# Gated cross-attention in fp32 on one core: where the opening computes its roots, holds its first key projection, transposes the context, and splits a query weight

**Trace summary.** One profiled execution on the slowest core, in us unless ns is written; L12 is line 12 of the kernel. 1 busy time (PEld: TensorE's weight loads), 2 busy tenths in 40 slices (PEclk: granted clock), 3 DMA queues, 4 the chain that ended last, 5 costly groups with the idle time before them and its releaser, 6 DMA issues.

```text
span 1452.1 us, 26102 instructions
## 1 busy us (share of the span) xinstructions
PE 1355.3 (93%) x7600; PEld 1148.6 (79%) x7600; DVE 972.2 (67%) x2403; ACT 853.2 (59%) x2237; POOL 869.8 (60%) x1052
## 2 busy tenths in 40 slices
PE   5899999999999999999999988889999999999736
PEld 5788888888888888888888776678888888888612
DVE  5456565565655665665665667578777787788876
ACT  3565565665666655655656643567777777777500
POOL 6575475575574764764854552577666766766333
PEclk9999999999999999999999999899999999999855
DMA  3010010010010100100110010111111111210001
GB/s 125 8 51 23 1 59 16 4 54 14 26 39 7 36 29 7 51 22 0 51 36 1 24 52 1 37 59 52 52 51 43 51 43 38 64 43 15 8 1 58
DMA packets 27877, 49.01 MB, mean 34 GB/s; under 512 B 4145, under 2 KB 4401, under 8 KB 27826
## 3 DMA queue, kind: packets, MB, share of 16 engines
q1 hardware_dynamic: 27826, 48.38, 10.8%
HBM read 46.27 MB, written 2.10 MB: 33 GB/s over the span
## 4 chain that ended last, share of the span: by engine, by line
PE 79%; DVE 10%; POOL 4%; ACT 4%; issue 3%; DMA 1%; SPq 0%; DVEq 0%; ACTq 0%; POOLq 0%
PE q_bank L294 9%; PE q_bank L296 9%; PE q_bank L295 9%; PE d_bank L294 6%; PE d_bank L296 6%; PE d_bank L295 6%; PE o_bank L294 4%; PE o_bank L296 3%; PE o_bank L295 3%; PE s_bank L1013 3%; PE t_bank L521 3%; PE s_bank L294 3%; PE s_bank L296 2%; PE s_bank L295 2%; PE o_bank L335 2%
## 5 line engine op out<-in xcount | busy, mean ns | idle before, releaser
L461 POOL TENSOR_TENSOR probs<-probs,rs 128x512 f32<-128x512 f32 x128 | 133.5, 1043 | 198.3 <-DVE rs L783 198.2
L675 ACT ACTIVATE probs<-s_bank,nb,rq 128x320 f32<-128x320 f32 x256 | 156.8, 620 | 157.7 <-DVE nb L774 157.7
L294 PE MATMUL q_bank<-xT_lo,wq_hi 128*128 128x512 f32 x480 | 197.4, 411 | 5.9 <-DVE vc_lo L872 3.8
L296 PE MATMUL q_bank<-xT_hi,wq_hi 128*128 128x512 f32 x480 | 191.0, 398 | 0.0
L295 PE MATMUL q_bank<-xT_hi,wq_lo 128*128 128x512 f32 x480 | 191.0, 398 | 0.0
L310 POOL TENSOR_TENSOR rq<-rq_var,mhalf 128x8 f32<-128x8 f32 x64 | 105.6, 1650 | 101.3 <-DVE rq_var L343 101.2
L318 POOL TENSOR_TENSOR sq<-sq 128x512 f32<-128x512 f32 x64 | 82.8, 1293 | 120.9 <-ACT sq L326 120.7
L814 DVE TENSOR_TENSOR qT_lo<-q_bank,qT_hi 128x512 fp32r<-128x512 f32 x60 | 41.5, 692 | 166.6 <-ACT sq L326 166.6
L326 ACT ACTIVATE sq<-q_bank 64x512 f32<-64x512 f32 x240 | 142.4, 593 | 9.1 <-PE t_bank L335 6.0
L294 PEld LDWEIGHTS q_bank<-xT_lo,wq_hi 128*128 128x128 f32 x480 | 91.3, 190 | 29.8 <-DVE vc_lo L872 6.1
L770 DVE TENSOR_REDUCE nmx<-s_bank 128x1 f32<-128x320 f32 x256 | 113.0, 482 | 2.6 <-PE s_bank L296 0.6
(11 more groups left out here) (328 smaller groups left out, 4265.0 us busy)
## 6 DMA issues: line engine op xcount, KB each, us to landing
raw_a<-in_wq SPq DMA_DIRECT2D x64, 256.0 KB, 2.6
raw_a<-in_wkv SPq DMA_DIRECT2D x32, 256.0 KB, 2.6
raw_o<-in_wo SPq DMA_DIRECT2D x32, 256.0 KB, 2.7
raw_o<-in_wo SPq DMA_DIRECT2D x8, 512.0 KB, 3.8
raw_a<-in_wo SPq DMA_DIRECT2D x8, 512.0 KB, 3.5
xs<-in_x SPq DMA_DIRECT2D x8, 256.0 KB, 4.5
out<-xs SPq DMA_DIRECT2D x8, 256.0 KB, 2.0
fwv<-in_fw SPq DMA_DIRECT2D x4, 256.0 KB, 2.6
```

Source lines behind the costliest of these rows:

```text
L294: pe.matmul(dst, lhs[0], rhs[1], start=start, stop=False)
L296: return pe.matmul(dst, lhs[0], rhs[0], start=False, stop=stop)
L461: pool.tensor_tensor(p2[:, :, 0:256], p2[:, :, 0:256], r2.to_broadcast([P, 2, 256]), ALU.mult)\
L675: act.activation(probs[:, par, j, 0:320], s_bank[j % 2][:, 0:320], ACT.Exp, bias=nb[:, par, j:j + 1], scale=rq[:, head, tile:tile + 1], ac ...
```

**Timings so far.**

- time, median of 3: 1452.26 us (1450.42 to 1453.17)
- profiled execution, own time: 1453.91 us
- its span: 1452.1 us
- TensorE busy: 1355.3 us (93%)
- VectorE / ScalarE / GpSimd busy: 972.2 / 853.2 / 869.8 us (67% / 59% / 60%)
- chain that ended last: TensorE 79%, VectorE 10%, GpSimd 4%, ScalarE 4%

**Task.**

```python
x = x + jnp.tanh(g_xattn[0]) * _L0_xattn_ref(_layernorm(x), ctx, Wq, Wk, Wv, Wo, q_norm_w, k_norm_w)
...
def _L0_xattn_ref(latents, context, Wq, Wk, Wv, Wo, q_norm_w, k_norm_w):   # 4 x 256 tokens, 4 x 64 context rows, 512 wide
    kv = jnp.concatenate([context, latents], axis=1)
    q = (latents @ Wq)   # 32 heads of 128
    k = (kv @ Wk)        # 8 heads of 128
    v = (kv @ Wv)
    q = rms_norm(q, q_norm_w)
    k = rms_norm(k, k_norm_w)
    probs = softmax(q k / sqrt(128))
    return (probs @ v) @ Wo
...
def _layernorm(x, eps=1e-05):
    m = jnp.mean(x, axis=-1, keepdims=True)
    v = jnp.var(x, axis=-1, keepdims=True)
    return (x - m) / jnp.sqrt(v + eps)
```

**Change tried.** In slot 2 GpSimd computes the roots of the first half ahead of the first split, and those of the second half behind all three. TensorE starts the first key projection once two token tiles have their low part (it was all four and the context), and transposes the context between the projections of the first and the second token tile. ScalarE and VectorE copy the context behind the first tile's keys and values. In slot 3 GpSimd normalizes the context key ahead of the split of a query weight. VectorE normalizes tiles 4 and 5 at the start of slot 3 and tiles 6 and 7 at its end. The gate and norm constants are computed in slots 3 and 4, and waited for where they are used.

```diff
--- before.py
+++ after.py
@@ -431,10 +431,12 @@
                     order = [0, 1, 2] if s == 2 else [s] if s < 6 else []
                 else:
                     order = [0, 1, 2] if s == 1 else [s - 1] if 3 < s < 7 else []
+                if at(g, s, -1, 2):
+                    norm_pool(pool, 0, [0])
                 for i in order:
                     piece(g + 1, i, (g + 1) * 6 + i)
-                    if at(g, s, -1, 2) and i in (0, 2):
-                        norm_pool(pool, 0, [i // 2])
+                if at(g, s, -1, 2):
+                    norm_pool(pool, 0, [1])
 
             def slot(g, s):
                 u = g * SLOTS + s
@@ -448,7 +450,7 @@
                 if s == 3:
                     piece_o(g, 2)
                     piece_o(g, 3)
-                if s >= 3 or (s == 2 and filling(g)):
+                if (s >= 3 or (s == 2 and filling(g))) and not at(g, s, -1, 3):
                     weights(g, s)
                 if at(g, s, -1, 6) or at(g, s, 0, 0):
                     query_norm_pool(pool, L, *before(g, s))
@@ -482,7 +484,7 @@
                         wait(pool, L.kt_mm, n)
                         pool.tensor_tensor(k_norm[:, i, :], k_raw[:, i, :], rk[:, i:i + 1].to_broadcast([P, HD]), ALU.mult)\
                             .then_inc(L.kn_ready, 1)
-                if s == 1:
+                if s == 1 or at(g, s, -1, 3):
                     weights(g, s)
                 if s == 2:
                     piece_o(g, 0)
@@ -584,6 +586,8 @@
                 o_need = g * SLOTS + (s - 2)
                 ob = o_bank[s % 2]
                 if at(g, s, -1, 2):
+                    pe.wait_ge(tr_lo, 2)
+                if at(g, s, -1, 3):
                     pe.wait_ge(tr_lo, HT + NCT)
                 if at(g, s, -1, 4) or at(g, s, -1, 5):
                     for i in range(2):
@@ -647,6 +651,8 @@
                             wait(pe, L.q_lo, k + 1, UNITS)
                         wait(pe, L.kv_free, n * 3 + (0 if even else 1))
                         project_kv(n, s, 0 if even else 2, q_bank)
+                    if at(g, s, -1, 2):
+                        context_columns(pe)
                     if even:
                         wait(pe, L.d_acc, t + 1)
                         project_kv(n, s, 1, d_bank)
@@ -699,6 +705,10 @@
                         raw = raw_o[:, i, :] if i < 2 else raw_a[:, i - 2, :]
                         act.copy(wo_s[0][:, i, :], raw).then_inc(L.wo_hi, 1)
 
+                if at(g, s, -1, 4):
+                    act.wait_ge(gate_in, 32)
+                    act.activation(tgx[:, :], gx[:, :], ACT.Tanh).then_inc(gate_set, 1)
+                    act.activation(tgf[:, :], gf[:, :], ACT.Tanh).then_inc(gate_set, 1)
                 if at(g, s, -1, 4) or at(g, s, -1, 5):
                     for i in range(2):
                         pre_high(act, HT + 2 * (s - 4) + i)
@@ -739,6 +749,9 @@
                                        accum_out=kss[:, i:i + 1])
                         if i < 2:
                             act.copy(vx[0][:, bn, i, :], src[:, HD:2 * HD]).then_inc(L.kv_act, 1)
+                            if at(g, s, -1, 2) and i == 0:
+                                for c in range(NCT):
+                                    tr_act(act, HT + c, cols(cT, c)[0])
                         else:
                             act.copy(vc_dup[0:CTX, bn, :], src[0:CTX, HD:2 * HD])
                             act.copy(vc_raw[:, 0, :], src[0:CTX, HD:2 * HD])
@@ -800,8 +813,17 @@
                             ins.then_inc(L.t_lo, 1)
 
                 if at(g, s, -1, 3):
-                    for i in range(HT, TILES):
+                    dve.wait_ge(norm_in, 64)
+                    for i in range(2):
+                        dve.scalar_tensor_tensor(out=kw[:, i:i + 1], in0=nw[:, 2 * i:2 * i + 1],
+                                                 scalar=float(HD) ** -0.5, in1=nw[:, 2 * i + 1:2 * i + 2],
+                                                 op0=ALU.mult, op1=ALU.mult).then_inc(kw_set, 1)
+                    for i in range(HT, HT + 2):
                         normalize(dve, 0, i, token_rows(i)).then_inc(xn_ready, 1)
+                    dve.wait_ge(kw_set, 2)
+                if at(g, s, 0, 0):
+                    dve.wait_ge(mask_in, 16)
+                    dve.wait_ge(gate_set, 2)
                 if at(g, s, -1, 4) or at(g, s, -1, 5):
                     for i in range(2):
                         pre_low(dve, HT + 2 * (s - 4) + i)
@@ -866,11 +888,17 @@
                         if i < 2:
                             dve.tensor_tensor(vx[1][:, bn, i, :], src[:, HD:2 * HD],
                                               vx[0][:, bn, i, :].bitcast(F32), ALU.subtract).then_inc(L.kv_free, 1)
+                            if at(g, s, -1, 2) and i == 0:
+                                for c in range(NCT):
+                                    tr_dve(dve, HT + c, *cols(cT, c))
                         else:
                             top = vc_dup[0:CTX, bn, :].bitcast(F32)
                             dve.tensor_copy(vc_dup[CTX:P, bn, :], top)
                             dve.tensor_tensor(vc_lo[0:CTX, bn, :], vc_raw[:, bn % 2, :], top, ALU.subtract)\
                                 .then_inc(L.kv_free, 1)
+                if at(g, s, -1, 3):
+                    for i in range(HT + 2, TILES):
+                        normalize(dve, 0, i, token_rows(i)).then_inc(xn_ready, 1)
             run_slots(dve, slot)
 
 
@@ -1384,6 +1412,8 @@
             pe.wait_ge(const_set, N_CONST)
             for t in range(HT):
                 pre_columns(pe, t)
+
+        def context_columns(pe):
             pe.wait_ge(c_in, 16 * NCT)
             for t in range(NCT):
                 tr_pe(pe, HT + t, context_rows(t))
@@ -1391,8 +1421,6 @@
         def pre_act(act):
             for t in range(HT):
                 pre_high(act, t)
-            for t in range(NCT):
-                tr_act(act, HT + t, cols(cT, t)[0])
 
         def pre_dve(dve):
             stats(dve, 0, [0])
@@ -1401,8 +1429,6 @@
                     normalize(dve, 0, t, token_rows(t)).then_inc(xn_ready, 1)
                 if t >= 2:
                     pre_low(dve, t - 2)
-            for t in range(NCT):
-                tr_dve(dve, HT + t, *cols(cT, t))
             stats(dve, 0, [1])
 
         pre1_bank = [s_bank[0], s_bank[1], t_bank[0], q_bank, d_bank, t_bank[1], q_bank, d_bank]
@@ -1881,9 +1907,6 @@
         @block.scalar
         def _(act):
             pre_act(act)
-            act.wait_ge(gate_in, 32)
-            act.activation(tgx[:, :], gx[:, :], ACT.Tanh).then_inc(gate_set, 1)
-            act.activation(tgf[:, :], gf[:, :], ACT.Tanh).then_inc(gate_set, 1)
             attn_act(act, layers[0])
             attn1_act(act, layers[1])
             ffn_act(act)
@@ -1891,14 +1914,6 @@
         @block.vector
         def _(dve):
             pre_dve(dve)
-            dve.wait_ge(norm_in, 64)
-            for l in range(2):
-                dve.scalar_tensor_tensor(out=kw[:, l:l + 1], in0=nw[:, 2 * l:2 * l + 1], scalar=float(HD) ** -0.5,
-                                         in1=nw[:, 2 * l + 1:2 * l + 2], op0=ALU.mult, op1=ALU.mult)\
-                    .then_inc(kw_set, 1)
-            dve.wait_ge(mask_in, 16)
-            dve.wait_ge(gate_set, 2)
-            dve.wait_ge(kw_set, 2)
             attn_dve(dve, layers[0])
             attn1_dve(dve, layers[1])
             ffn_dve(dve)
```

**Estimate beforehand.** TensorE was taken to set the time, busy for 93% of the span; 2.1 us from an earlier query projection, 2.1 us of idle time and half of up to 1.7 us of clock gave about 5.0 us: 1447.3 us, range 1445.2 to 1450.0.

**After the run.** Change in run time: -0.42%.

The changed kernel takes 1446.73 us (median of 6, 1443.0 to 1447.73); the kernel before, timed beside it, 1451.98 us (median of 6, 1450.31 to 1455.49). The ratio is 0.9958, with a 95% interval of 0.9942 to 0.9975: faster by 5.25 us in the medians, and by 3.6 to 8.4 us by the interval. The span of the profiled execution is 1445.8 us (its own time 1447.57) against 1452.1; TensorE is busy for 93% of it, as before.

The account below looks back on a forecast made before the run.

Parts of the forecast that it names:

- TensorE stands 2.1 us less: Ahead of the key transposes: context key ready near 24.5, before the query projection ends near 26, so 2.08 us idle goes.
- The clock, of which half of 1.7 us was counted: In the 4.00 us after the idle time: granted clock 0.58 stays high without the gap, up to 1.7 us saved.
- The roots 2.0 us earlier: In the opening: first roots, computed ahead of a weight split, ready about 2.0 us earlier, and the transposes with them.
- The second statistics 3.3 us earlier: On VectorE: second token statistics no longer behind two context tiles, 2.0 + 1.3 = 3.3 us earlier, near 15.6.
- The query projection 2.1 us earlier: First query projection: gains an estimated 2.1 us, less than the statistics, as VectorE reaches the context tiles only near 19.
- Nothing is taken back later: In the later groups: none of the about 5.0 us is taken back, as their order is unchanged.
- The start: In the opening, up to the first query projection: an estimated 2.1 us earlier.

Follow-up runs that it names:

- the third part: Against the kernel before: first projection held by two tiles alone, context behind it, second normalizations and constants moved, GpSimd's order kept; 1449.41 us, ratio 0.9983.

**Why the prediction held, and where it was off.**

The kernel went from 1451.98 to 1446.73 us, ratio 0.9958 (0.9942 to 0.9975); the forecast was 1447.3. The main cause is the wait that GpSimd's order made: TensorE stood 2.08 us ahead of the key transposes at 30.15 us until the context key was normalized, behind a query weight's split, and in the 4.00 us after it the granted clock was 0.58. With the key ahead of the weight the wait is gone and the clock there is 1.00. Between the two traces that is 2.24 us up to the key transposes and 1.55 us behind them, of 4.42 us by which the query sums moved. Made alone, this one move took 3.3 us off (ratio 0.9977, 0.9957 to 0.9997), and 3.1 us between roots and query sums. With the rest of the change made and only this move left out, the kernel took 1447.63 us (ratio 0.9974, 0.9955 to 0.9993), 1.44 us of waiting stood there and roots to sums took 1.49 us more than in the changed kernel: the low clock was gone without this move too.

Point by point:

- **TensorE stands 2.1 us less: right, with less room than said.** The key was expected near 24.5, before a query projection that ends near 26. It was ready at 26.69, against 27.1. The multiplication that makes it took 1.03 us, beside two normalizations of VectorE from 25.44 to 26.43; with the key alone moved, where they were over, it took 0.40. The idle time went from 2.08 to none. In the changed kernel with only this order put back, 1.44 us of idle time returned.
- **The clock, of which half of 1.7 us was counted: mis-sized.** All of it came, 5.55 - 4.00 = 1.55 us. But the reason given, that the low clock follows the gap, is only partly borne out. It was low in both profiles of the kernel before, behind 2.08 and 2.07 us, and in no other kernel, also not behind 0.68, 1.29 and 1.44 us. Each part made alone kept it high there, in one profile each (with the roots alone a slow stretch stood at 18.7 to 22.9 us instead), so these 1.5 us belong to no single part, and the parts' gains do not add up. The Trainium skill, in "Advanced Engine Details and Errata", section "Clock Domains", says that the array's clock is gated to 1.2 GHz when idle. The trace agrees for the wait of 2.08 us, behind which the granted clock reads 0.50 from 31 to 34 us, the level of 1.2 GHz; what sets it off here and not behind 1.44 us stays open.
- **The roots 2.0 us earlier: about right.** They end at 9.16 us on average over four kernels with the roots ahead, at 10.86 over four without: 1.70 us. In the profile of the changed kernel it was 0.95, since a token tile landed late. The roots now wait for the tokens (averages from 7.82), and no longer for the split of a weight.
- **The second statistics 3.3 us earlier: this step failed.** They moved from 18.89 to 17.39, 1.5 us. Of the 1.8 us missing, 1.05 are the roots, which in this profile came 0.95 us sooner and not 2.0. The context's new place gave 0.4 more than its 1.3 (with both moves of GpSimd and the old place the statistics start 9.44 us after the roots, in the changed kernel 7.74: 1.7), but VectorE lost 1.1. The prediction's sum took the normalizations as unchanged, but they took 1228 ns each instead of 957, 1.1 us over four. These are the two groups by line (mean ns of one behind the busy time), before and after:

```profile
L1332 DVE TENSOR_SCALAR xn<-xs,mv,rstd 128x512 f32<-128x512 f32 x4 | 3.7, 957 | 3.4 <-POOL rstd L1328 3.4
```

```profile
L1360 DVE TENSOR_SCALAR xn<-xs,mv,rstd 128x512 f32<-128x512 f32 x4 | 4.8, 1228 | 1.5 <-POOL rstd L1356 1.5
```

  With the roots ahead, GpSimd's two key weight splits run back to back beside them, from 9.62 to 14.67. In the kernel before, the next split was that of a query weight, and GpSimd paused for its transfer:

```profile
13.44 1.21 POOL L401 TENSOR_TENSOR wq_hi<-raw_a,ones 128x512 fp32r<-128x512 f32 x1 [0.43 <-DMA raw_a<-in_wq]
```

  That pause is not assured by the old order. With only the third part changed the roots stood behind the split as before, but the query weight had landed in time, GpSimd did not pause, and the normalizations took 1226 ns; with only the key moved, an edit that acts later, they took 1138. The four profiles with the roots behind a split average 1070 ns (957, 960, 1138, 1226), the four with the roots ahead 1227: 0.6 us over four. So some of the 1.1 us in this pair hangs on when a transfer landed and not on the change. With the roots ahead alone they took 1226 ns, and the kernel gained nothing clear of the noise (ratio 0.9994, 0.9978 to 1.0011; medians 2.0 us apart). The Trainium skill, "SBUF — State Buffer", section "SBUF: two separate sides", says that VectorE and GpSimd share one pair of ports as an exclusive lock. That fits a subtraction of two SBUF operands on VectorE (the low part of the context's values), 1.42 us beside a split in two runs, both with the query weight ahead of the key, and 0.28 in the changed kernel; that it is also what slows the normalization was not tested.
- **The query projection 2.1 us earlier: 0.80 in this pair of profiles, about 1.7 with the roots' average.** VectorE was expected to reach the context tiles near 19, and did at 20.55. From the roots to it the changed kernel takes 14.58 us, the one before 14.43 and 14.70. What the context's new place gave at the statistics, 9.44 to 7.74 us after the roots, pays for VectorE's slower normalizations and for the context's copies, which now stand behind the statistics (the context's projection waits 1.28 us for them). Without this part, both moves of GpSimd alone came to 0.9975 (0.9961 to 0.9990), and from roots to sums took 1.25 us more, in one profile. So this part helps the earlier roots reach the query; its worth in the whole time lies within the intervals.
- **Nothing is taken back later: right.** Up to 60 us the shift between the traces stays at 4.4 us. Further on it wandered to 8.2 and back to 6.4 us, at places where the granted clock differs. From 58.9 to 85 us the first profile of before had 0.90 and 0.82, a second profile of the same program had 1.00 at 70 to 80 us and a span of 1446.4 us instead of 1452.1. One pair of profiles must not be read for a gain of 5 us at its last instruction.

That the forecast came within 0.6 us of the measured time is in part luck: two errors nearly cancelled, and the interval is 4.8 us wide. The start brought 0.4 us less than the 2.1 forecast for it, the clock 0.7 more than the half that was counted. In the last stage GpSimd's addition of the squares, which precedes the query sums, gave back 0.17 us, as TensorE now waits longer for it there (idle 0.62 instead of 0.45 us).

**What to carry to other kernels.**

Where one engine serves several others in program order, put first what the bottleneck engine waits for next, and last what it needs later: here a split of 2.3 us stood ahead of the key, and TensorE then stood 2.08 us for that key. A short wait of TensorE may carry a slow clock behind it: here 2.1 us of waiting came with another 1.5 us lost to slow matmuls, waits of 0.68 to 1.44 us at the same place with none. When moving work of GpSimd forward, look at what VectorE does at that time, and judge a gain at a fixed point of the schedule close to the change, since the same program's total moved by more than the gain.

**What was not expected of the hardware.**

- The granted clock does not show every slow stretch. With the roots ahead alone its column reads 1.00 from 15 to 25 us, while matmuls of 256 columns came every 0.21 us until 22.9 and every 0.12 after. The changed kernel has such a stretch from 15.78 to 17.6 us, also at 1.00. In both traces the first record of the granted clock begins where the pace doubles, at 22.94 and 17.68 us; ahead of it there is no record, and the column reads 1.00 all the same. There the start-to-start time of the matmuls tells the level (1.2 or 2.4 GHz), not the column. By the timeline it costs the changed kernel nothing: VectorE's statistics end later, at 20.27, and the context waits for them.
- With the same wait of 1.40 us ahead of the first projection, one kernel started it at half pace for 4 us and another at full pace. In the latter the first clock record begins at 18.23 us, ahead of the projection at 19.15, in the former only at 22.94. What decides was not found.
- Runs of the same program spread by about twice what the change is worth: in 25 runs of the kernel before the fastest took 1446.05 us at a mean granted clock of 0.971, the slowest 1456.17 at 0.960.
